# Softmax maxima of an attention block: their transposes moved one slot of the schedule later

**Profiler page.** The page is one execution under the profiler, slowest core; times in us unless marked ns, Lnnn a source line. Parts: engine busy times, 40 slices in busy tenths (PEclk is TensorE's granted clock), DMA queues, the critical chain, the costliest instruction groups (busy, mean ns, idle before and its releaser), DMA issues.

```text
span 359.3 us, 6875 instructions
## 1 busy us (share of the span) xinstructions
PE 334.0 (93%) x2360; PEld 160.3 (45%) x2360; DVE 258.5 (72%) x563; ACT 207.7 (58%) x399; POOL 111.0 (31%) x191
## 2 busy tenths in 40 slices
PE   6999889999899999999999999999999999899886
PEld 3545345444443433533634434445434445445454
DVE  4956977986999787678688797677987778332353
ACT  5250166753456575876466666854767666685251
POOL 3937363524411234301302013002114033344121
PEclk9999999999999999999999999999999999999999
DMA  6547353302400002330230402300000000000000
GB/s 210 184 116 183 85 127 101 82 16 71 115 1 0 3 3 73 94 88 0 70 97 20 117 2 60 79 0 32 0 2 4 2 3 2 3 0 3 29 2 29
DMA packets 12641, 18.96 MB, mean 53 GB/s; under 512 B 3496, under 2 KB 8488, under 8 KB 12608
## 3 DMA queue, kind: packets, MB, share of 16 engines
q1 hardware_dynamic: 12320, 18.14, 18.3%
q10 hardware_dynamic: 288, 0.39, 0.3%
HBM read 12.98 MB, written 5.24 MB: 51 GB/s over the span
## 4 chain that ended last, share of the span: by engine, by line
PE 64%; DVE 10%; issue 10%; POOL 2%; ACT 2%; SPq 1%; DMA 1%; ACTq 0%; DVEq 0%; POOLq 0%
PE ps_o L1080 17%; PE ps L1060 13%; PE ps L1043 13%; PE ps L1014 4%; DVE tmax L878 4%; PE ps L1001 4%; PE ps L1038 3%; PE ps L950 2%; PE ps L1022 1%; PE ps L1007 1%; DVE rot L774 1%; PE ps L941 1%; SPq L419 1%; ACT pt L674 1%; PE ps L968 1%
## 5 line engine op out<-in xcount | busy, mean ns | idle before, releaser
L878 DVE TENSOR_REDUCE tmax<-ps 128x1 f32<-128x512 f32 (+3 forms) x304 | 185.7, 656 | 57.0 <-PE ps L1043 56.8
L674 ACT ACTIVATE pt<-ps 128x512 f32<-128x512 f32 (+1 forms) x304 | 161.1, 576 | 97.0 <-PE ps L1060 95.4
L1060 PE MATMUL ps<-qst,kst 128*128 128x512 bf16 (+3 forms) x384 | 110.3, 326 | 4.7 <-DVE rot L774 2.2
L1043 PE MATMUL ps<-kst,qst 128*128 128x128 bf16 (+3 forms) x576 | 113.2, 274 | 0.7 <-DVE fg L854 0.3
L1080 PE MATMUL ps_o<-pt,v_sb 128*32 128x512 f32 (+3 forms) x768 | 78.7, 496 | 2.0 <-ACT pt L674 1.1
L1043 PEld LDWEIGHTS ps<-kst,qst 128*128 128x128 bf16 x576 | 49.0, 98 | 65.5 <-DVE tmax L878 16.1
L570 POOL TENSOR_SCALAR_AFFINE_SELECT pt<-pt 128x512 f32<-128x512 f32 x64 | 40.3, 639 | 64.5 <-ACT pt L674 64.2
L1060 PEld LDWEIGHTS ps<-qst,kst 128*128 128x128 bf16 x384 | 34.8, 98 | 30.2 <-issue 5.3
L1022 PE MATMUL ps<-maska,identb 128*128 128x512 bf16 x124 | 35.4, 393 | 3.3 <-POOL maska L489 3.3
L533 POOL CAST negp<-negm 128x16 bf16<-128x16 f32 x16 | 3.1, 196 | 93.1 <-DVE negm L795 92.9
L1080 PEld LDWEIGHTS ps_o<-pt,v_sb 128*32 128x32 f32 x768 | 16.9, 108 | 29.2 <-ACT pt L674 16.1
(11 more groups left out here) (103 smaller groups left out, 256.2 us busy)
## 6 DMA issues: line engine op xcount, KB each, us to landing
qst<-qparts SPq DMA_DIRECT2D x48, 96.0 KB
kst<-kparts SPq DMA_DIRECT2D x48, 96.0 KB
qparts<-part SPq DMA_DIRECT2D x16, 96.0 KB, 1.9
kparts<-part SPq DMA_DIRECT2D x16, 96.0 KB, 1.9
xs<-in_x SPq DMA_DIRECT2D x4, 256.0 KB, 7.0
rope_sb<-in_rope SPq DMA_DIRECT2D x2, 512.0 KB, 6.0
qparts<-part SPq DMA_DIRECT2D x16, 64.0 KB, 1.8
out<-y SPq DMA_DIRECT2D x3, 256.0 KB, 2.0
```

The costliest lines, as they stand in the source:

```text
L674: act.activation(pt[:, G % NP, h0:h0 + nh, 0:w], src, ACT.Exp, scale=SCALE).then_inc(s_exp, 1)
L878: dve.tensor_reduce(dst, src, AX.X, ALU.max).then_inc(s_max, 1)
L1043: last = pe.matmul(dst[:, j * nk:(j + 1) * nk], qst[:, half, h, r * P:r * P + P], kst[:, kh, h, k0:k0 + nk], start=(kind != "diag"), stop= ...
L1060: last = pe.matmul(dst[:, j * w:(j + 1) * w], kst[:, kh, h, kt * P:kt * P + P], qst[:, half, h, c0:HALF], start=True, stop=True)
```

**Old kernel.**

| what | value |
|---|---|
| time, median of 3 runs | 363.44 us (361.28 to 364.03) |
| profiled execution, its own time | 361.05 us |
| its span in the profile | 359.3 us, granted TensorE clock 1.0 |
| TensorE matmuls busy | 334.0 us (93%) |
| VectorE busy | 258.5 us (72%) |
| ScalarE busy | 207.7 us (58%) |
| GpSimd busy | 111.0 us (31%) |
| chain that ended last, by engine | TensorE 64%, VectorE 10%, issue 10%, GpSimd 2%, ScalarE 2% |
| transposes of maxima (L961) | 16, from 38.9 to 304.9 us |

**Reference program.**

```python
h = _layernorm(x, axis=-1) * (1 + ca) + sa
q, k, v = (qkv[0], qkv[1], qkv[2])          # qkv = h @ qkv_w + qkv_b, by heads
q = _apply_rotary(q, rope)
k = _apply_rotary(k, rope)
scores = jnp.einsum('bhqd,bhkd->bhqk', q, k) * scale
scores = jnp.where(causal_mask, -jnp.inf, scores)
attn = jax.nn.softmax(scores, axis=-1)
out = jnp.einsum('bhqk,bhkd->bhqd', attn, v)
```

**Modification.** MAX_LAG goes from 3 to 4, and the extra lag of steps 0 and 4 from 2 to 1. So `max2` is put at the end of pass A plus 4 slots instead of 3 in 14 of the 16 steps (steps 8 and 12 among them), and stays at plus 5 in steps 0 and 4. The slots of pass A, pass B and the products with v are not changed. The `load` stages of the later units use MAX_LAG as well, and `put` places every later stage by what is already taken, so they can move with it.

```diff
-MAX_LAG = 3
+MAX_LAG = 4
...
     for s in range(len(STEPS)):
         put(a_end[s] - 1, "max1", s)
-        put(a_end[s] + (MAX_LAG + 2 if s in (0, 4) else MAX_LAG), "max2", s)
+        put(a_end[s] + (MAX_LAG + 1 if s in (0, 4) else MAX_LAG), "max2", s)
         if s % 2:
             put(v_end[s], "o", s)
```

**Forecast.** The prediction took TensorE to bound the kernel through the attention steps: 363.4 us before, less 2 us of stalls, plus 0.3 us for the shorter way to pass B, gave about 361.7 us, range 357.5 to 366.5.

**After the run.** New time over old: 1.0055, so slower.

| | before | after |
|---|---|---|
| time, median | 362.92 us (361.16 to 364.03) | 364.66 us (362.46 to 366.38) |
| ratio | | 1.0055, 95% interval 1.0035 to 1.0074 |
| profiled execution, its own time | 361.05 us | 363.60 us |
| its span, granted clock | 359.3 us, 1.0 | 361.9 us, 0.994 |
| TensorE matmuls busy | 334.0 us | 334.7 us |

A forecast was written before the change was run, and what follows sets the result against it.

The forecast's parts named there:

- TensorE bounds the kernel: Through the attention steps TensorE is 93% busy and most of the chain that ended last, so its standing still counts.
- The ceiling: TensorE's five waits on GpSimd's split shrink by up to 0.9 us each, about 4 us; hidden weight-load waits could add 1.
- Half of the stalls' time: Of the ceiling of about 4 us in TensorE's waits on the split, about half, 2 us, reaches the end.
- banks held by VectorE: Without the stalls TensorE comes sooner to a bank that isn't free, so only about half the gain, 2 us, is kept.
- A slot is about 0.91 us: The 16 transposes span 266 us over about 291 slots; moving back one slot shrinks most stalls by up to 0.9 us.
- Copy and DMA were to fit mostly in the time left to pass B: The way from the transposes to pass B gets one slot shorter; copy and DMA still mostly fit, costing 0.3 us.
- Shifts of neighbouring side stages: Side stages next to the moved transposes may shift either way; no size was given.
- The strongest way to the other side: In most of 14 steps copies come late behind exponentials, pass B waits some 0.4 us, later loads collide: about 367 us.
- less than 1% either way: Whole kernel's time within 1% of before: chance 0.60; faster by over 1% 0.24, slower by over 1% 0.16.
- the point forecast: Whole kernel at 361.7 us, from 363.4 us before, so slightly faster.

**Why the prediction was wrong.**

The path in question: when pass A of a step is done, VectorE makes the negated row maxima, GpSimd splits them into three parts, TensorE transposes those, ScalarE copies the result out of PSUM, and a small DMA writes it as extra rows into an operand of pass B, which cannot start without them. The change moves the transposes, the copy and the DMA one slot of the schedule later in 14 of 16 steps.

The main cause of the slowdown: in 11 of the 14 moved steps the new slot puts the transposes behind the products with v on TensorE, and ScalarE's copy behind an exponential whose scores stand behind those same products. The rows of maxima land so late that pass B, whose place is fixed, waits for them. With the five steps put back in which it waited newly or longer, the kernel took 0.9991 (0.9968 to 1.0014) of the time before, against 1.0055 (1.0035 to 1.0074) with the whole change, although nine steps kept the new place (four of them in the last unit, where pass B comes 20 slots later). One slot more raised this wait from 2.6 to 7.9 us and the time to 1.0254 (1.0220 to 1.0289). Moving the transposes back up is not enough, the copy has to come early as well: with the transposes alone put ahead of the products, the DMA still started 4.90 us behind the maxima (4.92 after the change, 3.59 before) and the kernel stayed at 1.0035. With the copy ahead of its exponential as well, the DMA started 3.44 us behind and the kernel came to 0.9958 (0.9928 to 0.9988). An early copy behind late transposes was not tried.

Point by point:

- That TensorE bounds the kernel held: its matmuls are busy for 92% of the span, and the time that the kernel lost shows up as waits of TensorE.
- The ceiling, five waits at up to 0.9 us or about 4 us: this step failed first. Two of the five waits on the split, 1.00 and 0.76 us, belong to steps 0 and 4, which keep their place. The diff says so, and the waits stand at 38.92 and 92.44 us of the trace, where those steps are. Only 2.7 of the 4.5 us could move.
- Half of the stalls' time, 2 us, was to reach the end: it was nothing that can be measured. With only nine steps moved, among them two of the three with a movable wait, the time from first to last maxima was 264.40 us, against 264.49 with none moved and the same side stages. The three movable waits (1.51, 0.87 and 0.31 us) vanished, and in the same steps the products with v waited 1.46, 0.87 and 0.62 us. They need exponentials (`pt`) that GpSimd has masked, and GpSimd does this directly behind the split. In step 5 the products start 2.06 us behind the maxima after the change, 2.07 before. That the order on GpSimd is the reason is read from the trace; no run changed it. The prediction looked for the loss at banks held by VectorE; that wait stayed at 1.4 us.
- "A slot is about 0.91 us": true as a mean, wrong for this slot. In 11 of the 14 steps the new slot holds products with v, about 1 us of matmuls by themselves. The transposes moved by 1.3 us in the median (1.98 to 3.25 behind the maxima), by 1.7 us in step 5 (1.38 to 3.06).
- Copy and DMA were to fit mostly in the time left to pass B, for 0.3 us: this is the term that turned the sign. The wait for the rows grew by 1.8 us on the matmul side (0.8 to 2.6) and by 3.3 on that of the weight loads (1.5 to 4.8; the two overlap); putting five steps back was worth 2.0 us from first to last maxima. Step 8 shows how it came about. Before, the DMA was issued at 194.45 and pass B's first matmul ran at 197.85; with 2.33 us from issue to use, as measured in this step after the change, 1.1 us of slack were left. The DMA moved by 1.8 us (2.83 to 4.62 behind the maxima), and pass B waited 0.40 us.
- Shifts of neighbouring side stages were left open either way: they went the good way. With the loads one slot later and the second half of one feed-forward layer one slot earlier, and the maxima as before, the kernel gave 0.9973 (0.9945 to 1.0001) and 0.7 us less from first to last maxima (264.49 against 265.19), which hid part of the cost.
- The strongest way to the other side was named rightly, copies late behind exponentials and pass B waiting 0.4 us each time; the waits that came are 0.32 to 0.42 us. But they came, new or longer, in only five steps, not in most of 14 (in four of the 14 pass B is 20 slots away), and the loads issued one slot later, the other half of that path, cost nothing. So the time is 364.66 and not 367 us. Giving most of the chance to less than 1% either way was sound; the point forecast took the wrong sign. The sum also started from 363.4 us, the median of 3 runs, 0.5 above that of 20.

Left open: with ScalarE's copy alone one slot late and the transposes at their old place, the kernel took 1.0097; which part of that is the late rows and which the PSUM bank given back late is not told apart, though the matmuls waited more on the bank (1.5 us) than additionally on the rows (0.3 us). Open too is what else than the rows was gained with transposes and copy both ahead (263.40 us from first to last maxima against 264.49 with the side stages alone); 0.4 us of it is less waiting for GpSimd. A split that does not stand ahead of the masking on GpSimd was not tried.

**What to carry to other kernels.**

A stall on one producer is worth moving away from only if the next instruction in the queue does not need something that comes after the same producer; follow the engine that is waited for one instruction further. A slot of a schedule is not a unit of time: look at what stands in the very slot that is crossed, on every engine that takes part in the stage, since a small copy that is placed behind an exponential inherits all that the exponential waits for. Lateness costs little until the slack of the consumer is used up, and then nearly all of it: the first slot cost 1.9 us, the second 6.8 us more. A change of half a per cent is best compared over a stretch that leaves out the start and the end, whose time varies by more from run to run.

**What the runs showed of the hardware.**

A small SBUF to SBUF DMA (48 x 128 bf16, issued from the sync queue) took the same time again and again, from issue to the matmul that waits for it: 2.25 to 2.33 us in all six waits after the change. The Trainium skill, in "DMA: Bandwidth & Descriptors", section "Anatomy of one DMA — SWDGE (gpsimd) path", gives about 2.0 us of fixed cost, most of it for the receipt of the write, for a DMA issued by GpSimd; this trace, of another queue and with the issue counted in, is near that with 2.25 to 2.33.

The clock fell once at the end of the profiled execution after the change. The stretch in question:

```profile
346.80:351.00 4.20, 4.20 (x16) 2.57 (x15) 1.27 (x8) 2.27 (x7) 0.47 (x1) 0.59 0.00 0
```

The columns are the stretch, its length, then the busy time of PE, PEld, DVE, ACT and POOL, the granted clock, the DMA share and GB/s. A granted 0.59 means most of these 4.2 us at 1.2 instead of 2.4 GHz, with TensorE busy throughout. In the 3 us from 343.00 to 346.00, ahead of the fall, the granted clock was 1.00 and TensorE busy for 2.28 us. Four matmuls of the feed-forward layer took 1.92 us in it:

```profile
348.98 1.92 PE L1001 MATMUL ps<-h2t,wfc_sb 128*128 128x256 f32 x4
```

The same four took 1.03 us before. From the transposes of `xn` (L941 at 345.31 after, 343.88 before) to the last products of the layer (356.89 after, 354.34 before) it is 11.58 against 10.46 us: 1.1 us for the clock. Of the 20 timed runs after, 8 show a mean clock of 0.994 or 0.995, with a median of 365.1 us; the other 12 have 364.6, still 1.7 us above the kernel before, so the clock is not the main cause of the slowdown. Whether the fall is a consequence of the change is open. None of the 47 runs of before whose clock is on record shows it, and none of the 12 with the side stages alone; with the transposes or the copy moved, 16 of the 49 runs of the five other kernels do, and in the trace with transposes and copy both ahead it stands at the same place (0.57 from 346.00 to 350.00 us).
